# FFN of a one-layer vision tower on one core: transposes of quantised weights and input blocks 1 to 3 given to the DMA engines

**Profile.** One profiled execution on the slowest core, in us unless ns is written; L12 is line 12 of the kernel. 1 busy time (PEld: TensorE's weight loads), 2 busy tenths in 40 slices (PEclk: granted clock), 3 DMA queues, 4 the chain that ended last, 5 costly groups with the idle time before them and its releaser, 6 DMA issues.

```text
span 148.2 us, 1949 instructions
## 1 busy us (share of the span) xinstructions
PE 114.5 (77%) x660; PEld 76.4 (52%) x660; DVE 123.2 (83%) x254; ACT 80.2 (54%) x152; POOL 32.6 (22%) x46
## 2 busy tenths in 40 slices
PE   0779979975978999999990008949999998798710
PEld 0769958963343686588880005425545333564400
DVE  0799589969899899999999990079989898999991
ACT  3204127031794873679317799048999970994000
POOL 6200000000000004900750000003656660005710
PEclk9999999995599999999999555699999999999985
DMA  4999800000000000000000000000000000001276
GB/s 113 365 392 374 369 24 2 0 0 0 0 0 2 4 0 0 0 0 0 4 0 0 2 0 0 0 0 0 0 4 0 0 2 0 0 4 71 86 227 183
DMA packets 3035, 8.26 MB, mean 56 GB/s; under 512 B 466, under 2 KB 722, under 8 KB 2898
## 3 DMA queue, kind: packets, MB, share of 16 engines
q1 hardware_dynamic: 2738, 7.62, 14.4%
q10 hardware_dynamic: 288, 0.52, 1.0%
HBM read 6.05 MB, written 2.10 MB: 55 GB/s over the span
## 4 chain that ended last, share of the span: by engine, by line
DVE 42%; PE 23%; ACT 18%; issue 10%; DMA 3%; POOL 1%; DVEq 0%; ACTq 0%; POOLq 0%
ACT early L783 7%; PE bank L470 6%; PE bank L410 4%; DVE middle L1226 4%; PE bank L440 4%; DVE state_mem L1233 4%; PE bank L415 4%; DVE wabs L1039 3%; DVE amax L1199 3%; DVE raw L1258 3%; ACT raw L888 3%; DMA early<-in_x 3%; ACT state_mem L881 2%; DVE h L1100 2%; PE bank L613 2%
## 5 line engine op out<-in xcount | busy, mean ns | idle before, releaser
L397 POOL TENSOR_TENSOR early<-raw,state_mem 128x512 f32<-128x512 f32 x10 | 13.0, 1300 | 32.4 <-ACT raw L888 32.4
L613 PE MATMUL bank<-state_mem,wqT 128*128 128x512 bf16 x80 | 18.4, 379 | 0.7 <-DVE state_mem L1189 0.6
L415 PE MATMUL bank<-restart,ident 128*128 128x512 bf16 x50 | 16.1, 483 | 1.6 <-DVE stats L1002 1.6
L881 ACT ACTIVATE state_mem<-bank,gscale 128x512 f32<-128x512 f32 x22 | 15.1, 747 | 1.2 <-PE bank L613 1.0
L783 ACT ACTIVATE early<-h,nmr,rstd 128x256 f32<-128x256 f32 x25 | 12.8, 587 | 3.8 <-DVE nmr L1010 3.8
L626 PE MATMUL bank<-wqT,middle 128*128 128x256 bf16 (+1 forms) x96 | 12.8, 274 | 2.4 <-DVE middle L1226 2.4
L557 PE MATMUL bank<-mixer_w,early 128*128 128x256 f32 x64 | 14.7, 382 | 0.0
L1199 DVE TENSOR_REDUCE amax<-early 128x1 f32<-128x1024 f32 x11 | 13.3, 1213 | 0.4 <-POOL early L397 0.3
L557 PEld LDWEIGHTS bank<-mixer_w,early 128*128 128x128 f32 x64 | 11.8, 190 | 2.6 <-issue 1.1
L613 PEld LDWEIGHTS bank<-state_mem,wqT 128*128 128x128 bf16 x80 | 7.4, 98 | 10.0 <-DVE early L1207 1.1
L386 POOL TENSOR_TENSOR bias_rows<-bias_rows 128x256 f32<-128x256 f32 x1 | 0.7, 722 | 52.3 <-DVE state_mem L1092 52.3
(11 more groups left out here) (148 smaller groups left out, 232.7 us busy)
## 6 DMA issues: line engine op xcount, KB each, us to landing
out<-early SPq DMA_DIRECT2D x7, 256.0 KB, 2.8
early<-in_x SPq DMA_DIRECT2D x1, 1024.0 KB, 9.0
wT<-in_dot_weights SPq DMA_DIRECT2D x1, 784.0 KB, 7.0
raw<-in_gate_rows SPq DMA_DIRECT2D x1, 768.0 KB, 10.8
raw<-in_up_rows SPq DMA_DIRECT2D x1, 768.0 KB, 12.1
raw<-in_down_rows SPq DMA_DIRECT2D x1, 768.0 KB, 13.5
early<-in_x ACTq DMA_DIRECT2D x2, 256.0 KB, 4.8
early<-in_x SPq DMA_DIRECT2D x2, 256.0 KB, 4.6
```

The costliest lines, as they stand in the source:

```text
L397: nc.gpsimd.tensor_tensor(act[:, u, :], up_s[:, m % UPS, :], silu[:, u % SIL, :], ALU.mult).then_inc(pool_act_ready, 1)
L415: nc.tensor.matmul(into[:, :], ident16[:, :], restart[:, 0:PAIR // 2].bitcast(bf16), start=True, stop=True)
L613: last = nc.tensor.matmul(dst[:, :], w, xqT[:, k, c, :], start=(c == 0), stop=(c == CH - 1))
L881: nc.scalar.activation(silu[:, u % SIL, :], bank[2 * (u % 3)][:, :], ACT.Silu, scale=gscale[:, 0, t:t + 1]).then_inc(silu_ready, 1)
```

**Timings so far.**

| what | value |
|---|---|
| time, median of 2 (lowest, highest) | 147.97 us (147.3, 148.63) |
| profiled execution: time, span | 149.93 us, 148.2 us |
| mean granted TensorE clock | 0.914 |
| busy: PE, VectorE (DVE), ScalarE (ACT), GpSimd (POOL) | 114.5, 123.2, 80.2, 32.6 us |
| VectorE's last clamp of quantised weights ends | 77.13 us |
| first and last gate or up matmul starts | 99.6, 120.6 us |
| largest magnitude of the hidden activation complete (`atop`) | 125.13 us |

**Computes.**

```python
def _act_fake_quant(x, clip_factor):
    scale = jax.nn.sigmoid(clip_factor) * jnp.max(jnp.abs(x)) / QMAX
    return jnp.clip(_ste_round(x / scale), -QMAX - 1.0, QMAX) * scale

def _weight_fake_quant(w):
    scale = jnp.max(jnp.abs(w), axis=1, keepdims=True) / QMAX
    return jnp.clip(_ste_round(w / scale), -QMAX - 1.0, QMAX) * scale
...
xq = _act_fake_quant(x, clip_x[0])
gate = jnp.einsum('bsh,ih->bsi', xq, _weight_fake_quant(w_gate))
up = jnp.einsum('bsh,ih->bsi', xq, _weight_fake_quant(w_up))
h = _act_fake_quant(jax.nn.silu(gate) * up, clip_down[0])
return jnp.einsum('bsi,hi->bsh', h, _weight_fake_quant(w_down))
```

**Patch.** SyncE issues six transposing DMAs, SBUF to SBUF: one for each weight matrix (128 x 1536 bf16, 12 tiles) as soon as VectorE has clamped it, and one for each of the input blocks 1 to 3 (128 x 1024 bf16, 8 tiles). They stand in SyncE's one queue in that order. TensorE's weight transposes and those of blocks 1 to 3 go, with their evictions; block 0 stays as it was. The filler ahead of the maximum's spread goes from 14 to 11 matmuls. `wqT`'s down part and `xqT`'s blocks 1 to 3 have the order of tiles that the DMA writes, and the matmuls read them through rearranged views.

```diff
-        WARM_NORM, WARM_PROJECT, WARM_FFN, WARM_DOWN, WARM_SCALE = 10, 4, 14, 16, 3
+        WARM_NORM, WARM_PROJECT, WARM_FFN, WARM_DOWN, WARM_SCALE = 10, 4, 11, 16, 3
...
+        def xqT_of(k, c):
+
+            if k == 0:
+                return xqT[:, 0, c, :]
+            return xqT[:, k, :, :].rearrange("p c t -> p (c t)").rearrange("p (i c q) -> p c i q", i=TPB, c=CH)[:, c]
...
             sp_eng.dma_start(mixer_w[:, :], mixer_weights).then_inc(mixer_in, 16)
+            for kind, wq in enumerate((wg_q, wu_q, wdn_q)):
+                sp_eng.wait_ge(wq_ready, kind + 1)
+                sp_eng.dma_start_transpose(wqT[:, 12 * kind:12 * kind + 12, :],
+                                           wq.rearrange("p a b -> p (a b)")).then_inc(wqT_in[kind], 16)
+            for k in range(1, NBLK):
+                half, g = divmod(k, R // TPB)
+                sp_eng.wait_ge(xq_ready, k + 1)
+                sp_eng.dma_start_transpose(xqT[:, k, :, :].rearrange("p c t -> p (c t)").rearrange("p (n q) -> p n q", q=P),
+                                           xq[:, half, g * TPB:(g + 1) * TPB, :].rearrange("p r c -> p (r c)")
+                                           ).then_inc(xqT_in[k], 16)
...
-            def ffn_weights_transposed():
-
-                for n in range(36):
...
+            def down_scales_spread():
 
                 pe.wait_ge(diag_ready, 1)
-                pe.wait_ge(wqT_ready, 2)
+                pe.wait_ge(mix_added, R // 2)
...
-            def xq_transposed(k):
...
+            def first_block_transposed():
+
+                pe.wait_ge(xq_ready, 1)
                 for c in range(CH):
-                    dst = xq_bank(k, c)
                     for i in range(TPB):
-                        half, r = divmod(k * TPB + i, R)
-                        last = transpose(dst[:, i * P:(i + 1) * P],
-                                         xq[:, half, r, c * P:(c + 1) * P], ident16[:, :])
-                    if c == CH - 1 or k == 0:
-                        last.then_inc(xqT_psum, 1)
+                        last = transpose(xq_bank(c)[:, i * P:(i + 1) * P], xq[:, 0, i, c * P:(c + 1) * P], ident16[:, :])
+                    last.then_inc(xqT_psum, 1)
...
-                if k < 2:
-                    pe.wait_ge(xqT_dve_ready, k + 1)
-                if k != 1:
-                    pe.wait_ge(xqT_ready, max(k, 1))
+                if k == 0:
+                    pe.wait_ge(xqT_ready, 1)
+                    pe.wait_ge(xqT_dve_ready, 1)
+                else:
+                    pe.wait_ge(xqT_in[k], 16)
...
+                    if u == 0:
+                        pe.wait_ge(wqT_in[kind], 16)
...
-            ffn_weights_transposed()
+            down_scales_spread()
             pe.wait_ge(xmax_ready, 1)
             keep_warm(WARM_FFN, own(1, 3))
             pe.wait_ge(xtop_ready, 1)
             spread(own(1, 2)[:, 0:P], xtop[:, 0:1]).then_inc(xtops_psum, 1)
+            pe.wait_ge(wqT_ready, 1)
             keep_warm(WARM_SCALE, own(1, 3))
-            xq_transposed(0)
-            for k in range(NBLK):
-                first = UNITS_BY_BLOCK[k - 1] if k else 0
-                for u in range(first, UNITS_BY_BLOCK[k]):
-                    if u == first + 2 and k + 1 < NBLK:
-                        xq_transposed(k + 1)
-                    gate_up(u)
+            first_block_transposed()
+            for u in range(NU):
+                gate_up(u)
+            pe.wait_ge(wqT_in[2], 16)
             keep_warm(WARM_DOWN, bank[7])
...
-            def ffn_weights_out(groups):
-                for g in groups:
...
+            def down_scales_out():
+                sc.wait_ge(dn_psum, 1)
+                nc.scalar.activation(dn_row[:, :], own(0, 1)[:, 0:C], ACT.Copy).then_inc(wqT_ready, 1)
...
-            def xq_out(k):
-                sc.wait_ge(xqT_psum, k + 2)
-                nc.scalar.activation(xqT[:, k, :, :].rearrange("p c t -> p (c t)"),
-                                     bank[6 + (k + 1) % 2][:, :].bitcast(bf16), ACT.Copy).then_inc(xqT_ready, 1)
...
                 if u == 0:
                     quantise_input(3)
-                    dve.wait_ge(xqT_psum, 3)
-                    nc.vector.tensor_copy(xqT[:, 1, :, :].rearrange("p c t -> p (c t)"),
-                                          bank[6][:, :].bitcast(bf16)).then_inc(xqT_dve_ready, 1)
```

More of the change, by code:

```diff
@@ L204, in own, with xq_bank @@
             return bank[OWN[half] + k]
[L206 to L210, removed]
+        def xq_bank(c):
+            return bank[6 + c][:, :].bitcast(bf16)[:, 0:BLK]
+        def xqT_of(k, c):
+            if k == 0:
+                return xqT[:, 0, c, :]
+            return xqT[:, k, :, :].rearrange("p c t -> p (c t)").rearrange("p (i c q) -> p c i q", i=TPB, c=CH)[:, c]
         def down_bank(n, i):
@@ L239, in build_tower @@
         winv_ready, wi_ready, wq_ready = sem("winv_ready"), sem("wi_ready"), sem("wq_ready")
-        wqT_psum, wqT_ready = sem("wqT_psum"), sem("wqT_ready")
+        wqT_ready = sem("wqT_ready")
+        wqT_in = [sem(f"wqT_in{kind}") for kind in range(3)]
+        xqT_in = [sem(f"xqT_in{k}") for k in range(NBLK)]
         diag_ready, dn_psum = sem("diag_ready"), sem("dn_psum")
@@ L612, in gate_up @@
                             if k1 is None:
-                                last = nc.tensor.matmul(dst[:, :], w, xqT[:, k, c, :], start=(c == 0), stop=(c == CH - 1))
+                                last = nc.tensor.matmul(dst[:, :], w, xqT_of(k, c), start=(c == 0), stop=(c == CH - 1))
                             else:
                                 last = nc.tensor.matmul(dst[n * REST:(n + 1) * REST, :], w[:, 0:REST],
-                                                        xqT[:, k, c, :], start=(c == 0), stop=(c == CH - 1))
+                                                        xqT_of(k, c), start=(c == 0), stop=(c == CH - 1))
                     last.then_inc(done, 1)
-            wdT = wqT[:, 24:36, :].rearrange("p (t c) n -> p t (c n)", c=CH)
+            wdT = wqT[:, 24:36, :].rearrange("p (c t) n -> p t c n", c=CH)
             def down_tile(n, i, t, start, stop):
@@ L625, in down_tile @@
                 rows = slice(0, P) if t < NT else slice((k % 2) * REST, (k % 2 + 1) * REST)
-                return nc.tensor.matmul(down_bank(n, i)[:, i * C:(i + 1) * C],
-                                        act_q[rows, unit_of[t, k], q * P:(q + 1) * P], wdT[rows, t, :],
+                return nc.tensor.matmul(down_bank(n, i)[:, i * C:(i + 1) * C].rearrange("p (c n) -> p c n", c=CH),
+                                        act_q[rows, unit_of[t, k], q * P:(q + 1) * P], wdT[rows, t, :, :],
                                         start=start, stop=stop, skip_group_check=True)
@@ L857, in _ @@
             nc.scalar.preload_act_table_set("silu_and_others")
-            ffn_weights_out(range(5))
-            def xq_out(k):
-                sc.wait_ge(xqT_psum, k + 2)
-                nc.scalar.activation(xqT[:, k, :, :].rearrange("p c t -> p (c t)"),
-                                     bank[6 + (k + 1) % 2][:, :].bitcast(bf16), ACT.Copy).then_inc(xqT_ready, 1)
+            down_scales_out()
             sc.wait_ge(xinv_ready, 1)
@@ L868, in _ @@
             sc.wait_ge(xqT_psum, 1)
-            nc.scalar.activation(xqT[:, 0, 0, :], xq_bank(0, 0), ACT.Copy).then_inc(xqT_ready, 1)
+            nc.scalar.activation(xqT_of(0, 0), xq_bank(0), ACT.Copy).then_inc(xqT_ready, 1)
             sc.wait_ge(gscale_ready, 1)
             for u, (t, k0, k1) in enumerate(units):
-                if u - 2 in UNITS_BY_BLOCK[0:2]:
-                    xq_out(2 + UNITS_BY_BLOCK.index(u - 2))
                 sc.wait_ge(gate_done, u + 1)
@@ L1188, in _ @@
             dve.wait_ge(xqT_psum, 2)
-            nc.vector.tensor_copy(xqT[:, 0, 1, :], xq_bank(0, 1)).then_inc(xqT_dve_ready, 1)
+            nc.vector.tensor_copy(xqT_of(0, 1), xq_bank(1)).then_inc(xqT_dve_ready, 1)
             quantise_input(1)
```

**Estimate beforehand.** The prediction took the kernel to wait, where the change acts, for TensorE's queue, with VectorE setting the pace in the gate and up units. Sum: 148.0 - 7.3 - 0.2 = 140.5 us, range 138 to 146.5.

**Outcome.** Run time went down by 5.0%.

| | kernel before | kernel changed |
|---|---|---|
| median | 148.66 us (10 runs, 147.3 to 149.12) | 141.66 us (11 runs, 139.89 to 142.63) |
| ratio | 1 | 0.9497, 95% interval 0.9448 to 0.9546 |
| span of the profiled execution | 148.2 us | 139.5 us |
| mean granted TensorE clock | 0.914 | 0.913 |
| busy: PE, DVE, ACT | 114.5, 123.2, 80.2 us | 109.8, 122.4, 74.3 us |

What follows compares the result with a forecast made beforehand.

Steps and rivals of the forecast that it cites:

- The queue: TensorE's queue ahead of the maximum's spread: 11 earlier fillers end at 88.1 us, the spread follows directly, 7.3 us leave the path.
- The transfers: Waits for six transposing DMAs: all hide at up to twice the 2.8 us of a plain 256 KB store.
- The rival in which tiles cost so much: Transposing transfers at 10 us per weight matrix, 6.7 per block: 152 us; tiles one by one: about 180 us; slower, chance 0.20.
- The units: Gate and up units: 0.2 us net gain, from VectorE's dropped copy and the lower clock in the first units.
- VectorE sets the pace there: Gate and up units: VectorE busy 16.31 of 17.50 us; only its 0.68 us copy surely counts, ScalarE's evictions mostly not.
- The other term, the clock: First gate and up units: they may meet the lower clock that the fillers start at; included in 0.2 us net.

**Why the prediction was right, and where its terms were off.**

**The main cause.** TensorE's in-order queue held the spread of the input's maximum behind the weights' transposes, their evictions and 14 fillers. With the transposes gone to the DMA engines, VectorE's wait for that spread fell from 7.67 us to 0.42 us, and the distance from maximum to spread by 7.24 us. With the weights alone moved the kernel took 142.87 us (ratio 0.9624), with blocks 1 to 3 alone 147.47 us (ratio 0.9914), against some 148.8 us: most of the gain hangs on the weights. The forecast gain was 7.5 us; by the ratio it was 7.5 us, between the medians 7.0 us. The time came out 1.2 us above the forecast 140.5 us, 0.7 us of it because the kernel before has a median of 148.66 us over ten runs, where the forecast started from the 148.0 us of two.

**The queue, forecast 7.3 us: right in place and size, with a margin that was not there.** It measured 7.24 us. The forecast took the fillers to start at the first maximum and to end 0.7 us before the whole one is reduced, at 0.386 us each. They took 0.44 us each (4.88 us for 11), all at the low clock, and ended at 87.86 us, when the maximum was just reduced (87.85 us); the spread followed at 87.91 us. By the same price a twelfth filler would, as an estimate, have held the spread up. The 7.24 us also belong to one execution of the kernel before, the one that the forecast was read from: with blocks 1 to 3 alone moved, and the queue as before, VectorE waited 6.37 us, because the clock rose earlier among the fillers. Taking only the fillers out of the kernel before cut the wait to 2.58 us, so fillers were two thirds of it; but the units then ran 1.88 us longer, at first at the low clock, and the time was 145.93 us. What the move to DMA brought is that the fillers could stand earlier, with nothing held behind them.

**The transfers, forecast hidden at up to twice a plain one: right.** They landed in 4.0 us (weights, 384 KB) and 3.2 us (blocks, 256 KB), where a plain store of 256 KB landed in 2.6 us, and in the trace nothing waited for them. The rival in which tiles cost so much that the kernel takes 152 us or more did not come. By the Trainium skill, "VectorE: DVE Perf Modes", section "The three transpose paths", one tile takes 1309 ns; the trace has 12 tiles in 4.0 us, a third of a microsecond each, so that figure for one tile is not to be multiplied by their number. By the Trainium skill, "Advanced Engine Details and Errata", section "X-Bar Transpose (TRN2)", transposing DMAs are as fast as regular ones; here the transposing one took 0.6 us longer (3.2 us against 2.6 us), though the two are not alike, as one writes SBUF and the other HBM.

**The units, forecast 0.2 us net: near by luck.** The stretch from the first gate matmul to the hidden maximum lost 0.41 us, but out of two terms of opposite sign that were both too small in the forecast.

The step that missed is that VectorE sets the pace there, so that only its copy of 0.68 us would surely count, ScalarE's evictions mostly not, and TensorE's 24 transposes not at all. At the full clock in both kernels, moving the blocks alone shortened the stretch by 1.73 us (25.51 to 23.78); with the fall of the clock in both, by 1.95 us (27.05 to 25.10). The row from which VectorE's pace was read (16.31 us busy of 17.50) has TensorE busy for 17.36 us, the fillers behind the units included, and it is TensorE's way through the units that became shorter: 21.34 us before, 19.62 us with the blocks moved, with 4.17 and 4.16 us from its last matmul to the hidden maximum. The transposes were 1.34 us of that. Where the other 0.4 us belong was not tried. In the changed kernel the chain of waits lies on TensorE from the first gate matmul to the last; in the kernel before it runs over ScalarE from 103.28 to 115.05 us, so that TensorE alone set the pace there is argued and not shown.

The other term, the clock, makes about 0.5 us in the forecast (0.68 - 0.2) and was taken for a start at the low level; it was instead a second fall, after the fillers had already brought the clock to 1.0. It cost 1.54 us with the work of before (27.05 against 25.51) and 1.32 us with the work of after (25.10 against 23.78). 1.73 - 1.32 = 0.41 us is what the change shows.

**What made the clock fall.** Between the spread and the first unit TensorE had gaps of 1.38 and 0.57 us. With five more fillers in the first and two in the second the clock stayed at 1.0 and the stretch took 23.79 us. With more fillers ahead of the spread (18 in place of 11), which began and ended earlier, it fell as before. So in this kernel the gaps are needed for the fall, but they are not the whole cause: the kernel before has gaps of nearly the same length and no fall. What it does have is a longer run of TensorE ahead of them, from 88.9 to 97.1 us with 0.4 us idle (here from 83.0 to 88.9 us); that this protects it was not tried. Each of these readings is of one execution of its kernel.

**What to carry to other kernels.**

Where an engine idles for a tiny operation of another (here a spread of 0.27 us that VectorE waited 7.67 us for), read what stands ahead of that operation in the other engine's queue; what must leave the queue is worth more than what it costs in busy time. Count fillers and evictions there as work of the path, and ask whether they can stand ahead of the event that is waited for. After moving such work away, look at the granted clock again: new idle time, or old gaps with less work in front of them, can give back more than a microsecond, as it did here.

**What the runs showed of the hardware that was not expected.**

- The transposing DMAs from SBUF to SBUF were waited for by nothing here, but they were not free to issue: SyncE's three weight issues took 1.44 to 1.78 us each and the three block issues 1.23 to 1.33 us, and the profile counts 8,338 packets under 512 B where it was 466.
- The granted clock can fall soon after it has risen: in the changed kernel it reached 1.0 at about 87.9 us and was back at 0.50 at about 91.3 us, in the second of two gaps of TensorE of 1.38 and 0.57 us; seven more fillers in those gaps kept it at 1.0.
